# A mixture-of-experts layer with a gated linear recurrence on one core: blocks queued while the router still runs, rows scattered by expert

## The chip, the cores and the metric

One core of one Trainium2 chip runs the whole kernel in one launch. The metric is the device time of a run in microseconds (us). Engines are called as in the profile: PE (TensorE; PEld its weight loads), DVE (VectorE), ACT (ScalarE), POOL (GpSimd) and SP (SyncE, which here only issues DMAs); PEq, SPq and so on are their sequencers.

## The reference

The input x is 4 batches of 1024 tokens of 128 values. Two branches read the same normalised tokens.

```python
xn = layernorm(x)
gate_x, gate_a = sigmoid(block_diag(xn, ig_w) + ig_b), sigmoid(block_diag(xn, ag_w) + ag_b)
log_a = -8 * gate_a * softplus(a_param);  a = exp(log_a)
normed = xn * gate_x * sqrt(clip(1 - exp(2 * log_a), 1e-7))
p = clip(shifted cumprod(a over time), 1e-7);  h = p * cumsum(normed / p)
logits = xn @ gate_w + gate_b          # 8 experts
top 2, softmax over the 2
y_e = (silu(((xn @ w1 + b1) * (xn @ w2 + b2)) @ wg + bg)) @ w3 + b3     # 128 -> 256 -> 256 -> 128
out = x + h + sum over the two experts of weight * y_e
```

## The kernel before

**Preparation.** Tokens are taken in 8 chunks of 512 (`CHUNKS`, 4 tiles of 128 each). DVE makes the statistics of a chunk (L663 to L670) and normalises half of it (L636 to L640), ACT the other half (L510); PE transposes (L953) into `xnT` and makes the router's logits (L944). `route` on DVE (L645) adds the bias and finds the top two. Only when all 8 chunks are routed does DVE rank the tokens by expert (L690 to L735), and then, with PE, list them: one-hot matrices times token numbers (L783 to L792, L989 to L995), from which `tab` is built (L800 to L822), a table of the rows to fetch and to write for each of `NBLK` = 39 blocks of 256 tokens of one expert. The normalised rows go to DRAM in one DMA (`xn_rows`, L311). ACT and POOL split every expert's weights into a high and a low float32r part (L503, L431). ACT also makes the gates (L551) and the powers and roots of the decay (L560 to L573).

**The blocks.** Each of 39 blocks runs through all engines, which work on neighbouring blocks at the same time (`step` of each engine; `has(k)` means that block j+k exists). PE: S1 (12 products of 256 columns with w1 and w2, high and low parts, L1022 to L1024), the transposes of the next block (L1045), S2 of the block before (12 products with wg), S3 of the one before that (14 products of 128 columns with w3 and the bias, L1066 to L1069), and one transpose of the recurrence (L1074). ACT: x1 (L582), xh (L586), act with Silu (L592), zh (L597), y (L603), sh (L608), h (L611). DVE: z (L872), the weights `wsel` of the block's rows (L885), the low parts xl, zl and sl (L887, L895, L898), a copy of `tab` (L892), and for 32 blocks one 128-token piece of the recurrence (`recur`: a maximum L851, a scan L855, a copy L859). POOL: two indirect gathers of rows (L450) and two indirect scatters of results into `expert_rows` (L479) per block. SP copies the block's weights within SBUF, 2 x 512 KB (L328, L337). Loops are of `BODY` = 4 blocks with `FIRST` = 4 blocks ahead of them and 3 behind; PE and SP load the experts' offsets into registers once per body. Beside the first blocks DVE runs four scans of 1024 columns (`clips`, L836) and, with POOL, four multiplies (`inputs`, L843, L458).

**The end.** When every scatter has landed (L356) SP fetches both result rows of all tokens in 8 DMAs of 512 KB (L360); DVE adds them (L923 to L929) and SP writes the output in 4 DMAs (L365).

Of the kernel before, what the change touches and what calls it, by code (L numbers as in the profile page):

```python
# [40 lines left out]
BODY = 4  # L41
# [11 lines left out]
ROW = P + TOPK  # L53
DUMP = TOPK * TOK
CHUNKS = 8
CT = NC // CHUNKS
YCHUNKS = 4
YT = NC // YCHUNKS
PADT = TIME + 1
HALF = TOK // 2  # L60
WARM = 20
LN_EPS, CLIP = 1e-5, 1e-7
FIRST = 4
LAST = FIRST + NC
TABLEN = NBLK + 8


def place(t):

    return t + t // TIME + 1  # L70


class At:
# [21 lines left out]

    def slot(self, k, n):
        return (self.u + k) % n
# [16 lines left out]
def steps(eng, step, peeled_before, peeled_after, beside={}):  # L114

    for j in peeled_before:
        step(At(j // BODY, j % BODY))
        if j in beside:
            work, parts = beside[j]
            for part in parts:  # L120
                work(part)
    with eng.Fori(0, (LAST - FIRST) // BODY) as base:
        for u in range(FIRST, FIRST + BODY):
            step(At(base, u))
    for j in peeled_after:
        step(At(j // BODY, j % BODY))


def build(nc, x, ig_w, ig_b, ag_w, ag_b, a_param, gate_w, gate_b, w1, b1, w2, b2, wg, bg, w3, b3, out):
    ctx = ExitStack()  # L130
    with ctx:
# [5 lines left out]

        rows_dram = nc.dram_tensor("xn_rows", (TOK, ROW), F32).ap()
        ys_dram = nc.dram_tensor("expert_rows", (DUMP + NT * P, P), F32).ap()

# [20 lines left out]
        gate_bias = sb("gate_bias", [P, 2])  # L161
        apar = sb("apar", [P, 1])
        spt = sb("spt", [P, 8])
        one = sb("one", [P, 1])
        sp8 = sb("sp8", [P, 3])
        rw = sb("rw", [P, E])
        rb = sb("rb", [P, E])
        iota = sb("iota", [P, P])
        token = sb("token", [P, TOPK * NC], F16)
        dump = sb("dump", [P, NT])  # L170
        st6 = sb("st6", [P, CT, 6])
        mv = sb("mv", [P, NC, 2])
        var = sb("var", [P, NC])
        std = sb("std", [P, NC])
        rstd = sb("rstd", [P, NC])
        shiftx = sb("shiftx", [P, NC])
        topf = sb("topf", [P, TOPK, NC])
        gap = sb("gap", [P, NC])
        egap = sb("egap", [P, NC])
        below = sb("below", [P, E * NC])  # L180
        tcount = sb("tcount", [P, E])
        tint = sb("tint", [P, E], I32)
        tiles = sb("tiles", [P, E])
        tend = sb("tend", [P, E])
        shift = sb("shift", [P, E])
        fa = sb("fa", [P, TOPK * NC], F16)
        fb = sb("fb", [P, TOPK * NC], F16)
        NB = 8
        ohA = sb("ohA", [P, 2, NT, NB], F16)
        ohB = sb("ohB", [P, 2, P, NB], F16)  # L190
        iotaB = sb("iotaB", [P, P, NB], F16)
        zeros = sb("zeros", [P, TOPK * NT], F16)

        eoff, eoff3 = (sb(name, [1, NBLK + 2 * BODY], I32) for name in ("eoff", "eoff3"))
        tab = sb("tab", [P, TABLEN, 4 * HALVES], U32)
        stage = sb("stage", [P, RING, 4 * HALVES], U32)
# [5 lines left out]
        sl = sb("sl", [P, KF, BLK], F32R)  # L202
        wsel = sb("wsel", [P, RING, HALVES])
        wprod = sb("wprod", [P, HALVES, TOPK])
# [4 lines left out]
        def behind(width):  # L209
# [6 lines left out]
        y = behind(RING * BLK)  # L216
        lst = y[:, 0:4 * NT].rearrange("p (k m) -> p k m", k=4)
        tok1 = y[:, 4 * NT:(4 + TOPK) * NT].rearrange("p (k m) -> p k m", k=TOPK)
        y = y.rearrange("p (s h f) -> p s h f", s=RING, h=HALVES)
        hb = behind(2 * P).rearrange("p (s q) -> p s q", s=2)  # L220

        early = ohB[:].rearrange("p r v c -> p (r v c)").bitcast(F32)
        mask, pose = (early[:, n * TOPK * NC * E:(n + 1) * TOPK * NC * E].rearrange("p (k c e) -> p k c e", k=TOPK, e=E)
                      for n in range(2))
        ends, eidx = early[0:1, 0:NBLK * E].rearrange("p (m e) -> p m e", e=E), early[0:1, NBLK * E:NBLK * (E + 1)]
        spare, at_col = mult[:], 0
        biasr = behind(BCOLS)[0:E, :]
        bias_m, bias_l = (behind(P // 2).bitcast(BF16)[0:E, :] for _ in range(2))
        raw = [t[:, n * WCOLS:(n + 1) * WCOLS] for n in range(3) for t in (gx, decay)] + [behind(WCOLS) for _ in range(2)]
        topi = behind(E * NC)  # L230
        posE = topi.rearrange("p (e c) -> p e c", e=E)
        topi = topi.bitcast(U32).rearrange("p (c e) -> p c e", e=E)
        upto = behind(E * NC)
        logit = upto.rearrange("p (c e) -> p c e", e=E)
        top = below[:].rearrange("p (c e) -> p c e", e=E)
        hmask = below[:, 0:HEADS * HW].rearrange("p (h j) -> p h j", h=HEADS)
        pos, posi, posa, posb = (below[:, n * TOPK * NC:(n + 1) * TOPK * NC] for n in range(4))
        posi, posa, posb = (t.bitcast(I32) for t in (posi, posa, posb))
        maskM = ohA[:].rearrange("p r m c -> p (r m c)").bitcast(BF16)[:, 0:E * NC].rearrange("p (e c) -> p e c", e=E)
# [6 lines left out]
        s_rows, s_yin, s_xback, s_out = sem("s_rows"), [sem(f"s_yin{g}") for g in range(YCHUNKS)], sem("s_xback"), sem("s_out")  # L246
        s_gath = [sem(f"s_gath{i}") for i in range(RING)]
        s_scat = [sem(f"s_scat{i}") for i in range(RING)]

        s_dve, s_pool, s_attn, s_hb = sem("s_dve"), sem("s_pool"), sem("s_attn"), sem("s_hb")  # L250
# [34 lines left out]
        def _(sp):  # L285
# [23 lines left out]
            for i in range(2):  # L309
                sp.wait_ge(s_xn[i], NC // 2)  # L310
# [800 lines left out]
```

## Time and profile before

| what | us |
|---|---|
| median of 3 runs | 336.98 (334.55 to 339.01) |
| the profiled execution | 336.25 |
| its span, first to last instruction | 334.5 |
| busy: PE, DVE, ACT, POOL | 247.0, 234.6, 207.5, 214.6 |

The span covers preparation, blocks and end. Register, branch, semaphore and DMA-issuing instructions are not counted as busy, so an engine that mostly issues DMAs is less idle than its busy share says. Recorded durations of neighbouring instructions overlap a little: what an instruction really takes of its engine is read from one start to the next.

### The profile page before, as it was taken

To read this page: it belongs to the slowest core of one execution; us is meant where nothing else is said; L and a number is where in the kernel's file an instruction comes from. 1 tells how busy PE (TensorE), PEld (TensorE's weight loads), DVE (VectorE), ACT (ScalarE), POOL (GpSimd) and SP (SyncE) were. 2 spreads that over 40 slices of the span, in tenths; PEclk is the share of its full clock that TensorE was granted. 3 is DMA by queue.
4 is the path that set the end of the run, shared out by engine and by line. 5 is a ranking of instruction groups with operands and counts; after the bars stand their busy time and mean duration, and the time that the engine had idled before them with its cause. 6 is when DMAs were issued, how large, how long until landed. Compare 5 with 4: busy or idle time off the path is not lost.

```text
span 334.5 us, 6824 instructions
## 1 busy us (share of the span) xinstructions
PE 247.0 (74%) x1812; PEld 223.3 (67%) x1814; DVE 234.6 (70%) x800; ACT 207.5 (62%) x477; POOL 214.6 (64%) x209
## 2 busy tenths in 40 slices
PE   0798469189455998997979989989899897884000
PEld 0698124165344998997979989979799896783000
DVE  6999989898589477575775776667586675446074
ACT  2688928792283487786867778767687776562000
POOL 8357987202889477777777777777777777645000
PEclk9999999655898799999999999999999999996555
DMA  7895000990184487775886777677586786692699
GB/s 189 239 300 159 3 0 0 212 233 1 40 282 154 136 288 259 251 266 209 287 245 239 252 291 250 233 248 276 201 301 233 246 287 185 179 277 83 182 290 296
DMA packets 51470, 69.44 MB, mean 208 GB/s; under 512 B 11297, under 2 KB 37953, under 8 KB 51457
## 3 DMA queue, kind: packets, MB, share of 16 engines
q1 hardware_dynamic: 45744, 58.96, 52.1%
q0 software_dynamic: 4992, 10.31, 13.4%
q10 hardware_dynamic: 720, 0.02, 0.1%
q8 instruction: 5, 0.08, 0.1%
q14 instruction: 9, 0.07, 0.1%
HBM read 18.88 MB, written 9.34 MB: 84 GB/s over the span
## 4 chain that ended last, share of the span: by engine, by line
DVE 23%; POOL 21%; PE 18%; issue 18%; DMA 11%; ACT 4%; SPq 3%; POOLq 1%; DVEq 0%; ACTq 0%
POOL rows L450 10%; POOL expert_rows L479 10%; DMA rows<-xn_rows,stage 5%; PE bank L1022 4%; PE bank L1024 3%; PE bank L1023 3%; DMA rows<-xn_rows,tab 3%; SPq L360 3%; DMA xnT<-expert_rows 2%; PE bank L995 2%; DVE st L663 2%; DVE xnT L836 2%; DVE mult L657 1%; PE bank L1045 1%; DVE shiftx L638 1%
## 5 line engine op out<-in xcount | busy, mean ns | idle before, releaser
L479 POOL DMA_INDIRECT expert_rows<-rows,stage x64 | 66.2, 1035 | 22.3 <-issue 18.0
L450 POOL DMA_INDIRECT rows<-xn_rows,stage x64 | 63.5, 992 | 19.5 <-issue 18.3
L1022 PE MATMUL bank<-xh,w 128*128 128x256 f32 x156 | 48.2, 309 | 9.7 <-DVE xl L887 9.7
L592 ACT ACTIVATE rows<-bank,bst 128x256 f32<-128x256 f32 x78 | 32.7, 470 | 30.5 <-PE bank L1024 30.5
L895 DVE TENSOR_TENSOR zl<-rows,zh 128x512 fp32r<-128x512 f32 x39 | 27.1, 695 | 34.9 <-ACT zh L597 34.8
L1022 PE MATMUL bank<-zh,wgs 128*128 128x256 f32 x156 | 47.3, 303 | 0.9 <-DVE zl L895 0.9
L1066 PE MATMUL bank<-w3t,sh 128*128 x156 | 42.9, 275 | 6.3 <-issue 4.1
L898 DVE TENSOR_TENSOR sl<-rows,sh 128x512 fp32r<-128x512 f32 x39 | 27.0, 692 | 27.7 <-ACT sh L608 27.7
L1024 PE MATMUL bank<-xl,w 128*128 128x256 f32 x156 | 45.1, 289 | 0.0
L1023 PE MATMUL bank<-xh,w 128*128 128x256 f32 x156 | 45.1, 289 | 0.0
L1024 PE MATMUL bank<-zl,wgs 128*128 128x256 f32 x156 | 44.1, 283 | 0.0
L1023 PE MATMUL bank<-zh,wgs 128*128 128x256 f32 x156 | 43.9, 281 | 0.0
L1067 PE MATMUL bank<-w3t,sh 128*128 x156 | 43.6, 279 | 0.0
L1068 PE MATMUL bank<-w3t,sl 128*128 x156 | 43.4, 278 | 0.0
L582 ACT ACTIVATE rows<-bank,bst 128x256 f32<-128x256 f32 x78 | 32.7, 470 | 12.7 <-PE bank L1024 10.6
L1022 PEld LDWEIGHTS bank<-xh,w 128*128 128x128 f32 x156 | 30.7, 197 | 10.5 <-issue 6.0
L872 DVE SCALAR_TENSOR_TENSOR rows<-bank,bst,rows 128x256 f32<-128x256 f32 x78 | 34.0, 477 | 4.3 <-ACT rows L582 4.3
L1066 PEld LDWEIGHTS bank<-w3t,sh 128*128 128x128 f32 x156 | 30.7, 197 | 7.4 <-issue 7.4
L450 POOL DMA_INDIRECT rows<-xn_rows,tab x14 | 19.5, 1395 | 23.5 <-DVE tab L822 19.5
L603 ACT ACTIVATE rows<-bank,wsel 128x128 f32<-128x128 f32 x78 | 24.4, 363 | 12.6 <-PE bank L1069 11.3
L1023 PEld LDWEIGHTS bank<-xh,w 128*128 128x128 f32 x156 | 30.7, 197 | 0.0
L1068 PEld LDWEIGHTS bank<-w3t,sl 128*128 128x128 f32 x156 | 30.5, 196 | 0.0
(185 smaller groups left out, 694.6 us busy)
## 6 DMA issues: line engine op xcount, KB each, us to landing
w<-wt SPq DMA_DIRECT2D x39, 512.0 KB
wgs<-wt SPq DMA_DIRECT2D x39, 512.0 KB
xn_rows<-rows SPq DMA_DIRECT2D x1, 2080.0 KB, 12.6
rows<-L_attn_x SPq DMA_DIRECT2D x8, 256.0 KB, 6.2
gx<-expert_rows SPq DMA_DIRECT2D x4, 512.0 KB, 7.0
xnT<-expert_rows SPq DMA_DIRECT2D x4, 512.0 KB, 7.2
out<-mult SPq DMA_DIRECT2D x4, 512.0 KB, 5.9
gx<-L_ffn_w SPq DMA_DIRECT2D x9, 128.0 KB, 3.6
```

The source lines that it names most:

```text
L450: g.indirect_dma_start(out=xg[:, at.slot(k, RING), h, :], out_offset=None, in_=rows_dram, in_offset=bass.IndirectOffsetOnAxis(ap=idx[:, h: ...
L479: g.indirect_dma_start(out=ys_dram, in_=y[:, at.slot(-3, RING), h, :], in_offset=None, out_offset=bass.IndirectOffsetOnAxis(ap=row[:, HALV ...
L582: a.activation(x1s[:, f, :], p_x1[:, f * BLK:(f + 1) * BLK], ACT.Identity, bias=bst[:, at.slot(0, RING), f:f + 1]).then_inc(s_x1, 1)
L592: last = a.activation(act[:, f, :], p_s2[:, f * BLK:(f + 1) * BLK], ACT.Silu, bias=bst[:, at.slot(-1, RING), 2 * KF + f:2 * KF + f + 1])
L872: last = v.scalar_tensor_tensor(z[:, f, :], p_x2[:, f * BLK:(f + 1) * BLK], bst[:, at.slot(0, RING), KF + f:KF + f + 1], x1s[:, f, :], ALU ...
L895: v.tensor_tensor(zl[:], z, zh[:].bitcast(F32), ALU.subtract).then_inc(s_zl, 1)
L1022: t.matmul(dst, w_hi, hi, start=start, stop=False)
L1023: t.matmul(dst, w_lo, hi, start=False, stop=False)
L1024: return t.matmul(dst, w_hi, lo, start=False, stop=stop)
L1066: t.matmul(to, sh[:, k, slots], w3t[:, 2 * k, bass.ds(e, P)], start=k == 0, stop=False)
L1067: t.matmul(to, sh[:, k, slots], w3t[:, 2 * k + 1, bass.ds(e, P)], start=False, stop=False)
L1068: t.matmul(to, sl[:, k, slots], w3t[:, 2 * k, bass.ds(e, P)], start=False, stop=False)
```

## The change

Only the core of the diff stands below. In words, by part:

- **Routing by chunk.** `route(g)` now also makes masks; PE counts ranks within the chunk with 5 small products (`ranks`), DVE adds a running count per expert and has each row's slot at once (`place_rows`). POOL scatters every token row, with its tags (the difference of the top two logits, token row, expert), twice into `slot_rows` in DRAM: 64 indirect DMAs of 128 rows, as chunks get ready. The one-hot listing, `tab` and the `xn_rows` DMA are gone.
- **Queue of blocks.** After chunk 4 the full blocks known so far are queued, the rest after chunk 8 (`enqueue`, `table`, `UPDATES`). SP brings a block's rows by one plain DMA (`bring_rows`) instead of POOL's two gathers. PE still waits for the last table before block 0.
- **Preparation reordered.** The weights' low parts go from POOL to DVE (`lows`), as does the multiply of the gate (`gated`); 3 raw buffers instead of 8; the gates use Tanh instead of Sigmoid; all four roots come before block 0 on ACT.
- **In the blocks.** PE multiplies `sh` with the high and low part of w3 in one product of 256 columns: 10 products instead of 14. ACT reads the high half, DVE adds the low half times the weight (two more DVE instructions). ACT has one more small Tanh (`wtanh`), DVE a small scaling, POOL four small instructions (`weigh`: is this block the row's first expert, its weight and its output row) and 2 scatters; 8 accumulating DMAs on POOL add x to the recurrence's result. DVE's `recur` shrinks to the scan; `clips`, `holds` and `inputs` are done by quarters of a batch beside 24 blocks. `BODY` is 8, POOL's loop is unrolled.
- **The end.** SP fetches results in 16 DMAs of 256 KB: the first four chunks when 23 blocks are scattered, the next three and the last when the blocks that hold their rows are (counts that DVE works out, `last_blocks`). All of these are issued after SP's last weights. DVE adds chunk by chunk (`add_rows`, 16 adds of 512 columns), ACT issues 8 output DMAs.

```diff
-BODY = 4
+BODY = 8
-FIRST = 4
+FIRST = 7
+LOOPED = FIRST + NC - BODY
+UPDATES = (4, CHUNKS)
...
+            def bring_rows(at, k):
+                sp.wait_ge(s_ready, at.plus(k + 1))
...
+                    sp.wait_ge(s_xl, at.plus(k - 3))
+                    if not at.static or at.plus(k - 4) >= FIRST:
+                        sp.wait_ge(s_lead, at.plus(k - 3))
+                sp.dma_start(xg[:, i, :, :], rows_at(slots_dram, of_block)).then_inc(s_xg[i], 16)
...
+            for n in range(CHUNKS):
+                pool.wait_ge(s_route, n + 1)
+                for c in range(n * CT, (n + 1) * CT):
+                    for k in range(TOPK):
+                        g.indirect_dma_start(out=slots_dram, in_=rows[:, c, :], in_offset=None,
...
+            def weigh(k):
+                pool.wait_ge(s_xg[s], k // RING * 16 + 16)
+                pool.wait_ge(s_wtanh, k - RING + 1)
+                own.mark(g.tensor_scalar(flag[:], routed[:, :, 3:4], of[:, k:k + 1], -2.0, ALU.is_equal, ALU.mult))
+                own.mark(g.tensor_tensor(both[:], routed[:, :, 0:2], flag[:].broadcast_to((P, HALVES, 2)), ALU.mult))
+                own.mark(g.tensor_tensor(pairs[:, s, :, :], both[:], routed[:, :, 0:3:2], ALU.add))
+                own.mark(g.tensor_copy(idx[:, k % BODY, :], pairs[:, s, :, 1]))
+                pool.sem_inc(s_lead, 1)
+            for j in range(NBLK):
+                if FIRST <= j + 4 < NBLK:
+                    weigh(j + 4)
+                pool.wait_ge(s_y, j + 1)
                 for h in range(HALVES):
+                    g.indirect_dma_start(out=ys_dram, in_=y[:, at.slot(0, RING), h, :], in_offset=None,
...
+                    pool.wait_ge(s_h, (n + 1) * CT + 1)
+                    g.dma_start(acc[:, part, :], xr[:, part, :], accum_op=ALU.add).then_inc(s_xadd[n], 16)
...
+                        eng.wait_ge(s_lead, at.plus(1))
+                    a.activation(wtanh[:, at.slot(0, RING), :], pairs[:, at.slot(0, RING), :, 0], ACT.Tanh, scale=0.5).then_inc(s_wtanh, 1)
+                if at.static and at.plus(0) == 0:
+                    rows_free(eng, 0, 3)
...
+                        last = v.scalar_tensor_tensor(to, p_y[:, h * BLK + P:(h + 1) * BLK], wsel[:, at.slot(-2, RING), h:h + 1], to,
+                                                      ALU.mult, ALU.add)
...
+            for g in range(CHUNKS):
+                route(g)
+                if g == CHUNKS - 1:
+                    gated(3)
+                for n in STATS[g]:
+                    stats(n)
+                if g in UPDATES:
+                    table(UPDATES.index(g))
+                place_rows(g)
+                if g + 2 < CHUNKS:
+                    inverse(g + 2)
+                if g == 2:
+                    softplus()
+                if g + 1 in UPDATES:
+                    enqueue(UPDATES.index(g + 1))
+                for e in LOWS[g]:
+                    lows(e)
+                if g in (3, 4, 6):
+                    gated((3, 4, 6).index(g))
+            table(len(UPDATES) - 1)
...
-                            t.matmul(to, sh[:, k, slots], w3t[:, 2 * k, bass.ds(e, P)], start=k == 0, stop=False)
-                            t.matmul(to, sh[:, k, slots], w3t[:, 2 * k + 1, bass.ds(e, P)], start=False, stop=False)
-                            t.matmul(to, sl[:, k, slots], w3t[:, 2 * k, bass.ds(e, P)], start=False, stop=False)
+                            t.matmul(both.rearrange("p (q c) -> p q c", q=2), sh[:, k, slots], w3t[:, 2 * k:2 * k + 2, bass.ds(e, P)],
+                                     start=k == 0, stop=False)
+                            t.matmul(high, sl[:, k, slots], w3t[:, 2 * k, bass.ds(e, P)], start=False, stop=False)
```

## Rows read from the trace of the kernel before

**Rows 1.** Busy time by stage: stage and length in us, then engines, clock, DMA
```profile
0.00:92.72 92.72, 60.40 (x236) 41.48 (x238) 79.09 (x308) 58.42 (x94) 53.41 (x58) 0.87 0.47 124
131.38:295.22 163.84, 148.36 (x1276) 144.40 (x1276) 107.46 (x396) 118.08 (x309) 123.71 (x123) 1.00 0.72 246
307.25:334.50 27.25, 0.00 (x0) 0.00 (x0) 10.53 (x9) 0.00 (x1) 2.26 (x2) 0.50 0.89 236
```

**Rows 2.** Chain of waits that ended last, by engine (the page's part 4)
```profile
DVE 23%; POOL 21%; PE 18%; issue 18%; DMA 11%; ACT 4%; SPq 3%; POOLq 1%; DVEq 0%; ACTq 0%
```

**Rows 3.** POOL in order of time: start us, us, instruction, idle before
```profile
199.06 0.98 POOL L450 DMA_INDIRECT rows<-xn_rows,stage  x1 [0.30 <-issue]
...
204.26 1.00 POOL L450 DMA_INDIRECT rows<-xn_rows,stage  x1 [0.30 <-issue]
```

**Rows 4.** PE in order of time: start of S3, of S1, of the next S1
```profile
200.81 0.23 PE L1066 MATMUL bank<-w3t,sh 128*128 x1
...
202.29 0.37 PE L1022 MATMUL bank<-xh,w 128*128 128x256 f32 x1
...
206.90 0.36 PE L1022 MATMUL bank<-xh,w 128*128 128x256 f32 x1
```

**Rows 5.** DVE in order of time, one block's step
```profile
121.33 0.69 DVE L898 TENSOR_TENSOR sl<-rows,sh 128x512 fp32r<-128x512 f32 x1 [0.63 <-ACT sh L608]
121.94 0.28 DVE L851 TENSOR_TENSOR decay<-decay,xnT  x1
122.14 0.87 DVE L872 SCALAR_TENSOR_TENSOR rows<-bank,bst,rows 128x256 f32<-128x256 f32 x2
122.93 0.47 DVE L855 TENSOR_TENSOR_SCAN rows<-decay,gx 128x128 f32 x1
123.32 0.13 DVE L885 CUSTOM_DVE_ANT_0 wprod<-rows,stage 128x2 f32<-128x2 f32 x1
...
123.46 0.42 DVE L887 TENSOR_TENSOR xl<-bank,xh 128x256 fp32r<-128x256 f32 x1
```

**Rows 6.** Who waited for whom: us in total, times, longest us
```profile
DVE zl L895 <- ACT zh L597: 34.8, 37, 1.9
...
PEld bank L1066 <- issue: 7.4, 6, 2.3
```

**Rows 7.** DVE in order of time, preparation: statistics of two chunks, routing, small steps
```profile
11.38 0.86 DVE L663 BATCH_NORM_STATS2 st<-rows 128x6 f32<-128x128 f32 x4
...
13.67 0.86 DVE L663 BATCH_NORM_STATS2 st<-rows 128x6 f32<-128x128 f32 x4
...
34.09 0.17 DVE L648 TENSOR_TENSOR mult<-bank,rb 128x32 f32<-128x32 f32 x1
...
35.26 0.17 DVE L648 TENSOR_TENSOR mult<-bank,rb 128x32 f32<-128x32 f32 x1
...
48.00 0.19 DVE L712 TENSOR_SCALAR tint<-tint 128x8 int32<-128x8 int32 x1
...
49.05 0.43 DVE L722 TENSOR_TENSOR mult<-mult,shift 128x256 f32<-128x256 f32 x1
```

**Rows 8.** Instructions grouped by line: busy us, mean ns of one
```profile
L1002 PE MATMUL bank<-sel,ident 128*128 128x512 bf16 x19 | 6.3, 504 | 0.2 <-issue 0.2
...
L573 ACT ACTIVATE mult<-mult 128x1024 f32<-128x1024 f32 x4 | 4.1, 1050 | 4.8 <-DVE mult L827 4.8
...
L573 ACT ACT_TABLE_LOAD x1 | 1.3, 1283 | 0.0
```

**Rows 9.** ACT in order of time: the first transposed chunk is copied out
```profile
11.77 0.58 ACT L515 ACTIVATE xnT<-bank 128x512 f32<-128x512 f32 x1
```

**Rows 10.** DVE and POOL in order of time, a long scan beside a gather
```profile
89.05 2.34 DVE L836 TENSOR_TENSOR_SCAN xnT<-xnT,one 128x1024 f32<-128x1024 f32 x1
...
90.05 2.09 POOL L450 DMA_INDIRECT rows<-xn_rows,tab  x1 [0.30 <-issue]
```

**Rows 11.** DVE in order of time: the last add
```profile
329.45 1.23 DVE L929 TENSOR_TENSOR mult<-mult,gx 128x1024 f32<-128x1024 f32 x1
```

More of the change, by code:

```diff
@@ L94, in has, with scans @@
         return not self.static or 0 <= self.plus(k) < NBLK
+    def scans(self):
+        return not self.static or FIRST <= self.plus(0) < LAST
     def slot(self, k, n):
@@ new lines, in _, with bring @@
+            done = []
+            def bring(at):
+                if at.has(2):
+                    bring_rows(at, 2)
+                if at.has(1):
+                    bring_first(at, 1)
+                if at.has(0):
+                    bring_second(at)
+                if at.static and LOOPED <= at.plus(0) < LOOPED + 2 * RING:
+                    n, i = divmod(at.plus(0) - LOOPED, RING)
+                    if n == 0 and i == 0:
+                        sp.wait_ge(s_until, 1)
+                    done.append(sp.value_load(until[0:1, n, i:i + 1], min_val=16 * HALVES * 5, max_val=16 * HALVES * 10))
+                if at.u % BODY == 1:
+                    load_coming(at)
+                if at.u % BODY == 6:
+                    load_experts(at)
@@ L370, in _ @@
+            for n in range(EARLY):
+                fetch(n)
+            for first, end, counts in ((EARLY, CHUNKS - 1, done[:RING]), (CHUNKS - 1, CHUNKS, done[RING:])):
+                for i in range(RING):
+                    sp.wait_ge(s_scat[i], counts[i])
+                    sp.sem_inc(s_done, 1)
+                for n in range(first, end):
+                    fetch(n)
         @block.gpsimd
@@ L613, in _ @@
             eng.sem_inc(s_h, 1)
-            roots(0)
-            steps(eng, step, range(-1, FIRST), range(LAST, NBLK + 2), beside={-1: (roots, (1, 2)), 0: (roots, (3,))})
+            step(At(-1, BODY - 1))
+            for b in range(BATCH):
+                part = slice(b * TIME, (b + 1) * TIME)
+                eng.wait_ge(s_m1, b + 1)
+                a.activation(mult[:, part], mult[:, part], ACT.Sqrt, scale=-0.25).then_inc(s_mult, 1)
+            a.activation(spt[:, 0:1], one[:], ACT.Silu)
+            steps(eng, step, range(0, FIRST), range(LOOPED, NBLK + 2))
+            orr = out.rearrange("b (c p) h -> p (b c) h", p=P)
+            acc = mult[:].rearrange("p (c h) -> p c h", h=P)
+            for n in range(CHUNKS):
+                eng.wait_ge(s_sum, n + 1)
+                a.dma_start(orr[:, n * CT:(n + 1) * CT, :], acc[:, n * CT:(n + 1) * CT, :]).then_inc(s_out, 16)
+            eng.wait_ge(s_out, 16 * CHUNKS)
         @block.vector
@@ L655, in route @@
                 own.sync()
+                own.mark(v.tensor_tensor(rows[:, part, P], top[:, :, 1], top[:, :, 0], ALU.subtract))
                 for c in tiles_in:
@@ L874, in step @@
                     last.then_inc(s_z, 1)
-                beside(1)
+                if at.scans():
+                    recur(at, batch)
                 if at.has(1):
@@ L907, in _ @@
[L907 to L914 removed]
+                if j == 0:
+                    last_blocks()
+                if j == 1:
+                    for q in range(4):
+                        inputs(0, q)
@@ new lines, in _ @@
+                if j == 2:
+                    for q in range(4):
+                        holds(0, q)
+            eng.sem_inc(s_hb, 1)
+            rows_free(eng, 6, CHUNKS)
+            assert TIME // P == BODY
+            with eng.Fori(0, BATCH - 1) as b:
+                eng.wait_ge(s_clips, b * 4 + 4)
+                eng.wait_ge(s_input, b * 4 + 4)
+                eng.wait_ge(s_holds, b * 4 + 4)
+                for u in range(FIRST, FIRST + BODY):
+                    step(At(b, u), b)
+                    if u < FIRST + 4:
+                        clips(b + 1, u - FIRST)
+                    else:
+                        holds(b + 1, u - FIRST - 4)
+                        inputs(b + 1, u - FIRST - 4)
```

1071 lines of the change are left out of this document (560 added, 511 removed).

## The prediction

> **What bounds the kernel now.** I began with the busy time of each engine by stage, cutting the span where z of block 0 starts (92.72 us), where z of block 7 does (131.38), at z of block 38 (295.22) and at the last y (307.25) [rows 1]. The reader should see three different kernels: a preparation in which DVE is busy 79.09 of 92.72 us while PE idles half the time; 31 equal steps in 163.84 us, 5.285 us each, in which no engine's busy share is above 91%; and an end of 27.25 us without a single product and with the DMA engines at 89%. Between them lie 38.66 us of filling (seven steps) and 12.03 of draining. The chain of waits, grouped by engine, names no single owner [rows 2], so I looked at the steps one engine at a time.
>
> POOL is what a busy share hides. Its step is four indirect DMAs, 199.06 to 204.26 = 5.20 us, each with about 0.30 us of issue in front [rows 3]. Over the stage that is 123.71 busy plus 123 x 0.30 = 160.6 of 163.84 us: 98% [rows 1]. POOL bounds the steps. PE comes next: an undisturbed step of PE, from one S1 to the next, is 202.29 to 206.90 = 4.61 us [rows 4], and six times it stood about 1.2 us for its registers (7.4 in all) [rows 6]. ACT has 118.08/31 = 3.8 us a step, the DMA engines 0.72 x 163.84/31 = 3.8 [rows 1].
>
> **The steps after the change, engine by engine.** *POOL* loses two gathers and keeps two scatters, 2 x 1.30 = 2.6 us. It gains four small instructions on 128 x 2 to 128 x 4 elements; no row shows one on POOL. From below they cost 4 x 0.1 (the like on DVE take 0.14 [rows 5]), from above four port collisions like the scan beside the gather, where 2.34 us of scan let the gather take 2.09 instead of 0.98 [rows 3, 10], so 4 x 1.1 = 4.4. They are far shorter than that scan, so I take 4 x 0.24 plus half a collision of 1.1, some 1.5. The DMA that adds x comes once in four steps at one to four us: 0.3 to 1.1 a step. POOL: 3.3 to 8, taken as 4.6 or less.
>
> *PE* issues four products with their weight loads fewer in S3. S3 with the transpose is now 200.81 to 202.29 = 1.48 us for 15 instructions [rows 4], 0.1 each; four fewer give 0.4, and the 256-column ones give none of it back if the weight load was what paced them, else all. PE: 4.2 to 4.6.
>
> *DVE* I count by starts, since records overlap [rows 5]: sl 0.61, zl the same, z 0.79, scan 0.39, xl 0.4: 2.8 us. The two sums and the copy around `recur` go. Two adds of a low half (128 columns out of PSUM, half of an xl, 0.25 each) bring 0.5, the scaling of weights 0.1: 3.4. In 24 of 31 steps a quarter of `clips` (256 columns of scan, twice 0.39 less overhead, 0.67) or of `holds` with `inputs` (two times 0.33) joins: 4.07. Before each zl DVE waited 34.8/37 = 0.94 us for zh [rows 6]; the inserts lie before or behind that wait and fill part of it. With 0.5 left, 4.6.
>
> *ACT* has a small Tanh more: 3.9. *DMA* adds 256 KB per four blocks, and the 1 MB of weights per block stay: 4.0.
>
> So after the change PE (4.2), DVE (4.1 and a wait) and perhaps POOL stand within half a microsecond of each other. What is late next when the gathers go is the chain z, zh, zl, S2, act, sh, sl, S3 through three engines; I take **4.6 us a step**, with ends 4.2 (PE alone) and 5.3 (POOL not freed). 31 x 4.6 = 142.6, and 3 for six body boundaries becoming three or four (1.2 us each [rows 6], less what is hidden): **145.6** instead of 163.84.
>
> *New waits.* SP's `bring_rows` waits for the queue entry, for xl and for the lead four blocks earlier; behind it in SP's queue lie weights of the next blocks. These conditions are met some three steps before PE needs the rows; 0 to 1 us a step, taken as 0. POOL's `weigh` waits for the rows and for `wtanh` of an old block, with two scatters queued behind; the results' ring of four buffers hides one step of that. ACT's `wtanh` stands first in its step and waits for POOL: x1 is queued behind it and PE's S1 behind that. `weigh` runs four blocks ahead, so nothing is due there unless POOL falls back; then the whole ring stops, which is the first rival.
>
> **Preparation, z(0) at 92.72 now.** DVE bounds it still. Statistics and normalising of a chunk take 13.67 - 11.38 = 2.3 us, the routing's arithmetic from the bias to the last small step 35.26 - 34.09 = 1.17 and the four searches and maxima 0.6 [rows 7]. `place_rows` is four small steps at about 0.2 (0.19 for the one of 128 x 8) [rows 7]: 0.85. The low parts that come from POOL are 1,280 columns per expert: at 0.61 per 512 [rows 5] 1.5 us. Together 6.4 x 8 = 51. The multiply of the gate is 4 x 1.2 = 4.8 (twice 0.61 per 1024), softplus 1.9, the two `enqueue` 3.1 + 3.6 (16 and 18 small steps on 72 columns, at 0.2), the tables 1.2. Sum: 63 to 66. The first transposed chunk is copied out at 11.77 + 0.58 [rows 9], so logits and the first route come at about 13.4, with some 6 us of DVE's work already done: the last table at 13.4 + 65.6 - 6 = 73. What goes is the ranking and the listing that ran after all routing: 19 one-hot products with 6.3 us of PE alone [rows 8].
>
> From the table on: PE's warm-up (20 products of 512 columns at 0.3 to 0.5 [rows 8], 6 to 10, beside DVE's end), transposes, ACT's copy xh, to 80. ACT now makes all four roots ahead of block 0: 4 x 1.05 + a table load of 1.28 + another back to Silu [rows 8] = 6.8 us. If they lie beside the router they cost nothing; if they are last, z(0) comes at 88. **z(0) at 88**, ends 82 and 96.
>
> POOL's 64 scatters begin at the first route, about 18.7, with the 1.30 us of [rows 3] each: 18.7 + 83.2 + 3.5 to land = 105.4, behind z(0). Early blocks need only the first four chunks; block 7 would come at 88 + 37 = 125, while POOL has 105.4 + about 9 for its first leads: covered by 10 us, as long as the scatter with its issue stays under some 1.45. The seven filling steps were 38.66; I take **37**, with ends 33 and 42, since clips of batch 0, `last_blocks` and the first inputs and holds are on DVE there.
>
> **End.** Drain 12.03 stays 12. Of the 27.25 us behind it, 0.89 x 27.25 = 24 us were DMA [rows 1], as all 4 MB of fetches stood behind the last scatter. By the counts, the first four chunks are fetched when 23 blocks are scattered and the next three by about block 33, though after SP's last weights; so half or more moves beside the last steps and the drain. What remains: 14 adds of 512 columns at 0.61 = 8.6, and from the last add to the end 334.5 - 329.45 - 1.23 = 3.8 us for the last output [rows 11]: **13**, ends 9 and 20 (all fetches late but overlapped with adds).
>
> **Sum**: 88 + 37 + 145.6 + 12 + 13 = 295.6 of span, 1.75 around it as now (336.25 - 334.5): **297 us** against 336.25. The profiled execution lies 0.2% under the median of 336.98, so no correction. A measurement of this kernel can tell about 2% (7 us) from no change.
>
> **A rule against the change.** What the trace shows: a gather of 0.98 us took 2.09 when DVE's scan with two SBUF inputs ran beside it [rows 3, 10]. The Trainium skill, "SBUF — State Buffer", section "Who interferes with whom", says that a VectorE operation with two SBUF inputs and a GpSimd operation that reads SBUF contend for a shared port, the later one standing until the other is done. By it, each of the four small POOL instructions would wait for whichever zl, sl or holds it meets, up to 4 x 0.61 = 2.4 a step. POOL's step would then be the 5.3 of the first rival; by the row, where scans of 128 columns are shorter than one scatter, half a collision.
>
> **Rivals.**
> - *POOL still bounds at 5.3 us a step* (2.6 + 1.1 + 1.6 of small instructions in collision, or an x-adding DMA that holds it). For it: 98% now, and every small instruction reads SBUF. Against: half the descriptors are gone. 88 + 40 + 167.3 (31 x 5.3 and 3) + 12 + 13 + 1.75 = **322**.
> - *Everything is hidden and PE bounds* at 4.2. For it: PE's back-to-back step of 4.61 shows that the other engines can keep up with it for whole steps. Against: DVE's inserts. 88 + 34 + 133 + 12 + 12 + 1.75 = **281**.
> - *Slower: the dispatch starves the blocks.* All 64 scatters run while DVE does statistics and low parts with two SBUF inputs. If each meets one, as the gather in [rows 10], it takes 2.09 + 0.3 = 2.4: 18.7 + 153 + 3.5 = 175, the first leads at 185 where z(7) should be at 125, and 60 us come on top: **357**. It decides on the side of slower from about 2.08 us per scatter with its issue (337 instead of 297). Against: in the loop they take 1.30 with DVE's sl, zl and xl, of two inputs each, beside them [rows 3, 5].
> - *Slower: Tanh beside Silu changes ACT's table twice a step.* A table load took 1.28 us [rows 8]; two per step put ACT at 3.9 + 2.6 = 6.5 less overlap, about 6.3: 31 x 1.7 more than the forecast, **354** with the filling steps. Against: the kernel uses Tanh for the gates as well, and nothing in the trace shows the pair. The Trainium skill, "ScalarE: Activation LUTs", section "Table sets: the hidden batching unit", says that one set is active at a time and a function outside it costs a reload.
>
> **How the numbers follow.** Forecast 0.54, its own range 288 to 308 (steps 4.4 to 4.9, z(0) 85 to 93); POOL's bound 0.20; all hidden 0.17; dispatch 0.05; tables 0.04. Range: from 279, just under the PE-bound case, to 320, which takes in most of POOL's, leaving out some 0.08 below and at the top of these and the 0.09 of the slower ones. Faster by over 2% (under 330): forecast, POOL's bound and PE's, 0.91 less 0.04 for several upper ends together: 0.87. Slower by over 2%: dispatch and tables, 0.08 with what mixes short of them. Within 2%: 0.05.
>
> **What would show it.** Right if z(0) lies at 85 to 93, z(7) to z(38) is 136 to 152, no table load stands in the loop, POOL's sum of busy and issue falls below 90% of the steps and the end behind the last y is under 17 us. A step near 5.3 with idle time before POOL's small instructions says the first rival; PE at 4.2 without waits the second; x1 waiting long for `wtanh` before block 12, the third. The forecast is wrong if SP's row fetches arrive late because weights stand ahead of them, or if z(0) waits on something other than DVE's list (a fetch of raw weights into only three buffers, the roots). The clock granted to PE, 0.87 over the preparation now [rows 1], would show an unprepared PE.

## The result and the profile after

The changed kernel takes **317.73 us** (median of 4 runs, 317.58 to 318.62) against 336.01 for the kernel before on the same chip: ratio 0.945, 95% interval 0.938 to 0.952. It is faster, but by 18 us where 39 were forecast. The profiled execution has a span of 315.70 us where the sum gave 295.6.

Busy time by stage, cut at z of block 0, of block 7 and of block 38; columns as in [rows 1]:

```profile
0.00:92.81 92.81, 50.70 (x212) 30.77 (x213) 69.36 (x367) 59.99 (x95) 66.98 (x88) 0.83 0.55 163
92.81:126.09 33.28, 28.84 (x225) 28.13 (x226) 26.41 (x86) 23.06 (x64) 22.44 (x26) 0.91 0.72 246
126.09:287.44 161.35, 144.47 (x1155) 135.34 (x1153) 124.27 (x315) 114.03 (x342) 116.84 (x192) 0.99 0.78 261
287.44:315.70 28.26, 7.13 (x43) 6.66 (x43) 15.67 (x29) 5.45 (x15) 13.71 (x12) 0.61 0.99 240
```

| part of the span | forecast | measured | difference |
|---|---|---|---|
| start to z(0) | 88 | 92.81 | +4.8 |
| z(0) to z(7) | 37 | 33.28 | -3.7 |
| 31 steps to z(38) | 145.6 | 161.35 (5.205 each) | +15.8 |
| drain, to the end of the last y | 12 | 11.65 | -0.4 |
| end behind the last y | 13 | 16.61 | +3.6 |

```profile
298.48 0.61 DVE L1044 SCALAR_TENSOR_TENSOR rows<-bank,wsel,rows 128x128 f32<-128x128 f32 x2 [1.14 <-ACT rows L711]
```

The line is DVE's last sum for a y, which ends at 299.09. Most of what is missing (15.8 of 20.1 us) lies in the steps: 5.285 us before [rows 1], 5.205 now. In the stage no engine's busy time stands above 90% (91% before). The chain by engine says more than it did in [rows 2]:

```profile
POOL 38%; issue 23%; DMA 3%; POOLq 1%; PE 1%; DVE 1%; ACT 1%
```

One engine owns it now: most of the issue is POOL's as well. The same engine in order of time over one block, where [rows 3] had four DMAs:

```profile
127.46 1.00 POOL L571 DMA_INDIRECT expert_rows<-rows,idx  x1 [0.30 <-issue]
128.46 0.34 POOL L552 TENSOR_SCALAR flag<-rows,of 128x2 f32<-128x2 f32 x1
128.89 0.48 POOL L554 TENSOR_TENSOR both<-rows,flag 128x4 f32<-128x4 f32 x1
129.45 0.20 POOL L556 TENSOR_TENSOR pairs<-both,rows 128x4 f32<-128x4 f32 x1
129.72 0.18 POOL L560 CAST idx<-pairs 128x2 uint32<-128x2 f32 x1
130.77 1.29 POOL L571 DMA_INDIRECT expert_rows<-rows,idx  x1 [0.87 <-POOL idx L560]
132.37 0.99 POOL L571 DMA_INDIRECT expert_rows<-rows,idx  x1 [0.30 <-issue]
133.38 0.34 POOL L552 TENSOR_SCALAR flag<-rows,of 128x2 f32<-128x2 f32 x1
```

From one `flag` to the next 4.92 us, and nothing in it is a wait for another engine. The reader should look at the brackets: a scatter behind a scatter starts 0.30 us after it, the first scatter behind the small instructions 0.87. POOL's groups (busy us, mean ns of one, idle before) give the sum of a mean step:

```profile
L571 POOL DMA_INDIRECT expert_rows<-rows,idx x78 | 82.1, 1052 | 46.9 <-POOL idx L560 23.6 <-issue 21.4 <-DVE rows L1044 1.9
...
L552 POOL TENSOR_SCALAR flag<-rows,of 128x2 f32<-128x2 f32 x32 | 15.5, 484 | 0.4
...
L556 POOL TENSOR_TENSOR pairs<-both,rows 128x4 f32<-128x4 f32 x32 | 13.6, 425 | 2.5
...
L580 POOL DMA_DIRECT2D mult<-L_attn_x x7 | 10.2, 1463 | 0.0
...
L554 POOL TENSOR_TENSOR both<-rows,flag 128x4 f32<-128x4 f32 x32 | 9.7, 304 | 2.7
...
L560 POOL CAST idx<-pairs 128x2 uint32<-128x2 f32 x32 | 8.8, 277 | 2.2
```

Two scatters 2.10, the issue between them 0.30, the start behind the small instructions 0.87, the four small ones 0.484 + 0.304 + 0.425 + 0.277 = 1.49, the gaps between these (0.4 + 2.7 + 2.5 + 2.2)/32 = 0.24: 5.00 us, and the DMA that adds x comes on top in six of the 31 steps. Over the stage POOL's 116.84 busy and 31 x (0.30 + 0.87 + 0.24) of starts and gaps make 160.6 of 161.35 us, over 99%. The waits (us in total, times, longest) show the other end of it: ACT stands for POOL's lead, and DVE for ACT.

```profile
ACT wtanh L679 <- POOLq L562: 45.5, 31, 2.4
DVE rows L1016 <- ACT rows L685: 32.1, 32, 3.4
POOL expert_rows L571 <- POOL idx L560: 23.6, 27, 0.9
```

POOL's queue is full long before the steps. First and last dispatch scatter, and the first scatter of results:

```profile
21.21 1.20 POOL L536 DMA_INDIRECT slot_rows<-rows,posu  x1 [5.95 <-DVE posu L812]
...
111.23 0.96 POOL L536 DMA_INDIRECT slot_rows<-rows,posu  x1 [0.30 <-issue]
...
116.12 0.99 POOL L571 DMA_INDIRECT expert_rows<-rows,idx  x1 [3.93 <-issue]
```

64 scatters in (112.19 - 21.21) = 91 us, 1.42 each where 1.30 were forecast. The end of the chain, and the first of the 16 fetches of results as SP's queue shows it:

```profile
300.50 1.46 POOL expert_rows L571
301.96 1.26 POOLq L147
303.22 8.24 DMA mult<-L_attn_x
311.48 0.70 DVE mult L1006
```

```profile
277.19 5.28 SPq L403 DMA_DIRECT2D wgs<-wt  x2
283.22 0.38 SPq L411 DMA_DIRECT2D gx<-expert_rows  x1
```

The last item is POOL's last accumulating DMA, 8.24 us to land, while the DMA engines are at 99%. No table load stands in the steps: the last one is at 90.71.

### The profile page after: what moved, and what is told of

It reads as the page before. It is cut to its first block, busy times and chain, and to the rows that moved or that the text cites. A ratio compares the mean times of both kernels' runs of the same rounds, so it can differ in the third digit from the quotient of the medians.

```text
span 315.7 us, 6730 instructions
## 1 busy us (share of the span) xinstructions
PE 231.2 (73%) x1632; PEld 200.9 (64%) x1633; DVE 235.7 (75%) x796; ACT 202.5 (64%) x513; POOL 220.0 (70%) x316
## 4 chain that ended last, share of the span: by engine, by line
POOL 38%; issue 23%; DMA 3%; POOLq 1%; PE 1%; DVE 1%; ACT 1%
POOL expert_rows L571 17%; POOL pairs L556 4%; POOL flag L552 4%; POOL slot_rows L536 4%; POOL both L554 3%; POOL idx L560 3%; POOL mult L580 3%; DMA mult<-L_attn_x 3%; POOLq L571 1%; DVE mult L1006 0%; POOLq L147 0%; PE bank L1236 0%; PE bank L1191 0%; PE bank L1193 0%; ACT rows L685 0%
## 5 line engine op out<-in xcount | busy, mean ns | idle before, releaser
L571 POOL DMA_INDIRECT expert_rows<-rows,idx x78 | 82.1, 1052 | 46.9 <-POOL idx L560 23.6
L536 POOL DMA_INDIRECT slot_rows<-rows,posu x64 | 71.8, 1121 | 25.2 <-issue 18.9
L1191 PE MATMUL bank<-zh,wgs 128*128 128x256 f32 x156 | 48.0, 308 | 1.2 <-DVE zl L1036 1.2
L1236 PE MATMUL bank<-w3t,sh 128*128 x156 | 42.4, 338 | 6.2 <-issue 4.0
L1192 PE MATMUL bank<-zh,wgs 128*128 128x256 f32 x156 | 44.6, 286 | 0.0
L1191 PEld LDWEIGHTS bank<-xh,w 128*128 128x128 f32 x156 | 30.2, 194 | 16.9 <-DVE rows L1016 7.4
L679 ACT ACTIVATE wtanh<-pairs 128x2 f32<-128x2 f32 x39 | 8.0, 204 | 45.6 <-POOLq L562 45.5
L1238 PE MATMUL bank<-w3t,sl 128*128 x156 | 34.9, 224 | 0.0
L1191 PEld LDWEIGHTS bank<-zh,wgs 128*128 128x128 f32 x156 | 30.5, 195 | 1.5 <-issue 1.5
L1192 PEld LDWEIGHTS bank<-zh,wgs 128*128 128x128 f32 x156 | 30.6, 196 | 0.0
L1193 PEld LDWEIGHTS bank<-zl,wgs 128*128 128x128 f32 x156 | 30.5, 196 | 0.0
L1193 PEld LDWEIGHTS bank<-xl,w 128*128 128x128 f32 x156 | 30.4, 195 | 0.0
```

The source lines that it names most:

```text
L536: g.indirect_dma_start(out=slots_dram, in_=rows[:, c, :], in_offset=None, out_offset=bass.IndirectOffsetOnAxis(ap=posu[:, c, k:k + 1], axi ...
L571: g.indirect_dma_start(out=ys_dram, in_=y[:, at.slot(0, RING), h, :], in_offset=None, out_offset=bass.IndirectOffsetOnAxis(ap=idx[:, at.sl ...
L1191: t.matmul(dst, w_hi, hi, start=start, stop=False)
L1192: t.matmul(dst, w_lo, hi, start=False, stop=False)
L1193: return t.matmul(dst, w_hi, lo, start=False, stop=stop)
L1236: t.matmul(both.rearrange("p (q c) -> p q c", q=2), sh[:, k, slots], w3t[:, 2 * k:2 * k + 2, bass.ds(e, P)], start=k == 0, stop=False)
```

## The experiments

Theory Q was formed from these rows: POOL's one queue, from its first dispatch scatter to its last, sets the time, and its content is 5 us a block. The rivals stand with each run. All medians, each with the kernel before on the same chip. There were three chips, on which the kernel before took 338.20 (first four rows), 337.28 (next four) and 337.97 us (last four), and 336.01 beside the changed kernel; so a difference of some 2 us between rows of different chips says nothing.

| run | us (range) | ratio to before, 95% |
|---|---|---|
| weigh_dve | 300.99 (300.17 to 301.36) | 0.889 (0.883 to 0.895) |
| weigh_twice | 340.28 (339.19 to 341.40) | 1.009 (1.005 to 1.012) |
| roots_first | 317.65 (317.05 to 320.16) | 0.941 (0.933 to 0.948) |
| adds_earlier | 317.52 (316.18 to 318.70) | 0.938 (0.931 to 0.945) |
| weigh_pairs | 309.99 (308.86 to 313.05) | 0.923 (0.914 to 0.932) |
| dve_w3_old | 304.76 (303.70 to 305.82) | 0.905 (0.899 to 0.912) |
| fetch_sooner | 316.42 (313.04 to 317.38) | 0.937 (0.928 to 0.946) |
| dve_roots | 298.98 (297.70 to 301.28) | 0.887 (0.881 to 0.893) |
| w3_old | 314.98 (313.60 to 320.16) | 0.934 (0.926 to 0.942) |
| no_x_add | 304.29 (303.35 to 305.78) | 0.902 (0.895 to 0.908) |
| dve_roots_adds | 296.79 (294.50 to 297.74) | 0.879 (0.871 to 0.886) |
| dve_roots_adds_fetch | 300.95 (300.15 to 302.20) | 0.893 (0.886 to 0.899) |

**weigh_dve.** POOL's `weigh` and `s_lead` go; what DVE did in seven blocks it does in all.

```diff
-                    if at.static and at.plus(1) < FIRST:
+                        if not at.static or at.plus(1) >= BODY:
+                            eng.wait_ge(s_scat[s], at.quarter(1) * (16 * HALVES) - 16 * HALVES)
                         v.scalar_tensor_tensor(chosen[:], ...
...
-                        eng.wait_ge(s_lead, at.plus(1))
+                    eng.wait_ge(s_xl, at.plus(1))
...
-                if FIRST <= j + 4 < NBLK:
-                    weigh(j + 4)
```

> The four small POOL instructions per block go; DVE works out lead, weight and row with its three instructions in all 39 blocks, not only in the first seven, and ACT's small Tanh waits for DVE instead of POOL. Theory Q (POOL's one queue, from its first dispatch scatter at 21 us to its last scatter at 302, sets the time): the step between z(7) and z(38) falls from 5.2 us to 4.4 to 4.7, where DVE and PE are the next in line, and the time from 317.7 to 296 to 304. Rival R (the round through PE, ACT and DVE sets the step and POOL is only filled up by it): DVE's 0.41 us more per step is not hidden, the step stays at 5.1 to 5.5, the time at 315 to 327.

300.99 us: Q's case. The steps' stage, and the largest wait:

```profile
128.07:272.44 144.37, 137.66 (x1150) 131.53 (x1149) 133.11 (x408) 117.16 (x342) 75.43 (x68) 1.00 0.87 289
```

```profile
POOL expert_rows L548 <- DVE rows L1021: 67.1, 35, 2.7
```

144.37/31 = 4.66 us a step, although DVE has three instructions more. POOL, which waited for nobody, now waits 67 us for results. PE and DVE are at 95% and 92%: the forecast's 4.6 is what the other engines can do once POOL is out of the way.

**weigh_twice.** Two of the small instructions repeated.

```diff
                 own.mark(g.tensor_tensor(both[:], ...
                 own.sync()
+                own.mark(g.tensor_scalar(flag[:], routed[:, :, 3:4], of[:, k:k + 1], -2.0, ALU.is_equal, ALU.mult))
+                own.sync()
+                own.mark(g.tensor_tensor(both[:], ...
+                own.sync()
```

> Two of POOL's four small instructions (flag and both) are done twice, in 32 of 39 blocks. Theory Q: each repeat costs its 0.48 and 0.30 us and twice 0.08 of a gap, 0.94 a block, so 32 x 0.94 = 30 us more: 344 to 350. Rival R: POOL has room, under 322.

340.28, 22.6 more, 0.7 a block. That is the sign and three quarters of the size of Q, under its 344 to 350: POOL had no room. The repeats themselves (first line `flag`, second `both`) took 0.67 and 0.24, and the two instructions behind them met fewer collisions than without them (`pairs` 0.21 in the mean instead of 0.43, `idx` 0.19 instead of 0.28).

```profile
L556 POOL TENSOR_SCALAR flag<-rows,of 128x2 f32<-128x2 f32 x32 | 21.5, 671 | 3.1
...
L558 POOL TENSOR_TENSOR both<-rows,flag 128x4 f32<-128x4 f32 x32 | 7.7, 241 | 2.7
```

With 0.7 us a block more on POOL all that the change had won is gone (ratio 1.009).

**weigh_pairs.** Leads for two blocks behind every second pair of scatters.

```diff
-                if FIRST <= j + 4 < NBLK:
-                    weigh(j + 4)
+                if (j + 4 - FIRST) % 2 == 0:
+                    for k in (j + 4, j + 5):
+                        if FIRST <= k < NBLK:
+                            weigh(k)
```

> POOL works out leads for two blocks behind every second pair of scatters instead of for one behind each; the same instructions in all. Theory Q with a price for the change of kind (the first scatter behind small instructions starts 0.87 us after them, a scatter behind a scatter 0.30): 16 such changes fewer, 16 x 0.57 = 9 us: 306 to 311. Rival (that gap is a wait for the result of the block, not POOL's own): 316 to 319.

309.99, 7.7 less with the same instructions. Between the two blocks there is a smaller gap instead, in the second line's bracket below, so a pair saves 0.57 - 0.27 = 0.30 (16 x 0.30 = 4.8 us); and the four small instructions took 1.36 in the mean instead of 1.49 (32 x 0.13 = 4.2). Two causes of like size, not one; together they would be 9.0. The rival's 316 to 319 did not come: the gap is POOL's own and no wait for the block's result.

```profile
144.60 0.52 POOL L560 CAST idx<-pairs 128x2 uint32<-128x2 f32 x1
145.39 0.30 POOL L552 TENSOR_SCALAR flag<-rows,of 128x2 f32<-128x2 f32 x1 [0.27 <-POOL idx L560]
...
147.37 1.07 POOL L573 DMA_INDIRECT expert_rows<-rows,idx  x1 [0.87 <-POOL idx L560]
```

**no_x_add.** The eight `g.dma_start(acc..., accum_op=ALU.add)` and the waits on them are gone.

> The eight accumulating DMAs are left out, so the output lacks x. Theory Q: each takes 1.46 us of POOL and some 0.3 of issue, seven of them inside the steps and one at the end, so 7 x 1.0 (a step with one took 6.0 instead of 5.0) and 3 to 6 at the end: 304 to 309. Rival (POOL has room for them): 315 to 318.

304.29: 13.4 less, 11.8 in the profiled executions. The output lacks x. The stage of the steps takes 153.71 us instead of 161.35, so 7.6 are of the steps and 4.5 of the drain and end (23.73 instead of 28.26). Six of the DMAs lie in the steps and not seven, as the expectation has it (the seventh is at 298.74, in the drain), so each cost 1.3.

```profile
126.46:280.17 153.71, 142.63 (x1155) 133.76 (x1153) 124.48 (x315) 114.05 (x342) 109.76 (x186) 1.00 0.75 264
280.17:303.90 23.73, 6.53 (x44) 5.89 (x43) 15.57 (x29) 5.47 (x15) 10.84 (x10) 0.65 0.94 260
```

**roots_first.** The loop of four roots stands ahead of `step(At(-1, BODY - 1))` instead of behind it.

> ACT takes the four roots and their table load before its first copy xh, in a gap of 3.7 us where it waits. Both theories have z(0) some 3 us earlier, at about 90. Theory Q: POOL's queue doesn't start earlier, so the time stays at 317 to 318.5. Rival S (the start of block 0 sets what follows): 314.5 to 315.5.

317.65: no change, as Q has it. But z(0) moved by 0.9 us only, from 92.81 to 91.92, and both theories had 3. ACT in order of time:

```profile
82.67 1.28 ACT L725 ACT_TABLE_LOAD   x1
83.97 3.90 ACT L725 ACTIVATE mult<-mult 128x1024 f32<-128x1024 f32 x4
87.77 0.36 ACT L689 ACTIVATE xh<-bank 128x256 fp32r<-128x256 f32 x1
...
91.24 0.84 ACT L685 ACTIVATE rows<-bank,bst 128x256 f32<-128x256 f32 x2 [1.51 <-PE bank L1193]
```

The copy xh now waits for the roots, and x1 for S1 behind it: the wait changed place. So this is a test with 0.9 us and not with 3; z(7) stands at 126.00 against 126.09.

**w3_old.** S3 as before the change, result by ACT alone.

```diff
-                            t.matmul(both..., sh[:, k, slots], w3t[:, 2 * k:2 * k + 2, bass.ds(e, P)], ...
-                            t.matmul(high, sl[:, k, slots], ...
+                            t.matmul(to, sh[:, k, slots], w3t[:, 2 * k, bass.ds(e, P)], ...
+                            t.matmul(to, sh[:, k, slots], w3t[:, 2 * k + 1, bass.ds(e, P)], ...
+                            t.matmul(to, sl[:, k, slots], w3t[:, 2 * k, bass.ds(e, P)], ...
```

> One part of the change undone, the rest left: S3 with 14 products of 128 columns, the result by ACT alone. Theory Q: PE's 0.4 us more and DVE's 0.6 us less per step both lie beside POOL's queue, so the time stays at 316 to 319. Rival R (PE and DVE in the path): 308 to 313 if DVE is, 326 to 331 if PE is.

314.98, with a range of 313.60 to 320.16, below Q's 316 and above both of R's cases: no cost of undoing it, perhaps a small gain, which this run can't tell from nothing. PE's saving was not in the path. Where a gain would come from can be read: POOL's four small instructions took 1.35 us a step in the profiled execution instead of 1.49, and the step 5.08 instead of 5.205.

**dve_w3_old.** The same on top of weigh_dve.

> On top of DVE working out the leads: S3 as before the change, 14 products of 128 columns, and the result by ACT alone, without DVE's two adds. PE gets about 0.4 us a step more, DVE 0.6 less. If PE sets the step now that POOL doesn't: 301 + 31 x 0.3 to 0.4 = 310 to 314. If DVE does: 290 to 297. If both are tied: 299 to 305.

304.76, 3.8 more than weigh_dve: the case of a tie, at its upper end. Once POOL is out of the way the merged product is worth 0.08 us a step (4.74 against 4.66). PE's undisturbed step grew by less than the 0.4 of the expectation, from 4.40 (256.96 to 261.36 in weigh_dve) to 4.57 (259.18 to 263.75), so about half of PE's 0.17 is given back; that DVE's two adds are what gives it back was not tested by itself.

**adds_earlier.** The last two accumulating DMAs one block earlier. The expectation has them ahead of the scatters of blocks 36 and 37; in the run they stand behind these, and the last one was issued at 302.88 instead of 303.22. So it is a weak test.

> The last two of POOL's accumulating DMAs (x onto the recurrence's result) are issued before the scatters of blocks 36 and 37 rather than behind those of 37 and 38. Theory Q: what ends last is the last of these DMAs, at the end of POOL's queue; it is issued some 4 us earlier and the time falls to 312 to 315. Rival (the fetch of the last chunk's results ends as late, as its scatters now come 3 us later): 316 to 319.

317.52: no change. Its chain no longer ends with x but with the fetch of the last chunk, which takes as long:

```profile
297.05 5.79 DMA expert_rows<-rows,idx
...
303.54 8.40 DMA xnT<-expert_rows
```

**fetch_sooner.** `fetch(0)` to `fetch(3)` behind `bring` of blocks 31 to 34.

> SP issues the fetches of the first four chunks' results between the weights of the last eight blocks (behind blocks 31 to 34) instead of behind all weights. If the end is set by DMA traffic (6.8 MB in the last 28 us, at 99%), 2 MB move ahead of it, into steps with 22% to spare: 311 to 315. Theory Q alone (POOL's last scatter, then a fetch that takes what it takes): 316.5 to 318.5.

316.42, between the cases. z(38) to the end is 25.13 us instead of 28.26, but the eight steps from z(30) take 42.47 us instead of 41.01. Half of the 3.1 us was given back there, and with what the steps before lost z(38) comes 2.3 us later.

```profile
247.30:289.77 42.47, 37.65 (x290) 36.26 (x289) 28.20 (x74) 29.64 (x89) 30.89 (x50) 0.92 0.89 284
289.77:314.90 25.13, 6.45 (x43) 5.89 (x43) 15.80 (x29) 5.45 (x15) 13.64 (x12) 0.65 0.85 201
```

**dve_roots.** weigh_dve and roots_first together.

> On top of DVE working out the leads: the four roots ahead of ACT's first copy, as in the run where it brought nothing. Theory Q: with POOL's queue off the path for the steps, what block 0 gains (about 2 to 3 us) reaches the end unless block 7 waits for POOL's 64 dispatch scatters: 298 to 300 against 301. Rival S, that the start never matters: 300.5 to 302.

298.98, 2.0 less than weigh_dve with ranges that meet. z(0) came 2.2 us earlier in the profiled executions (92.29 against 94.49), z(7) 0.3 (127.75 against 128.07). The time lies in Q's case, but the two runs are of different chips and their ratios to the kernel before (0.887 and 0.889) are the same within their intervals. Inconclusive.

**dve_roots_adds.** With it the last two accumulating DMAs ahead of the scatters.

```diff
+                if j >= NBLK - 3 and j < NBLK - 1:
+                    n = j - (NBLK - 3) + CHUNKS - 2
+                    pool.wait_ge(s_h, (n + 1) * CT + 1)
+                    g.dma_start(acc[:, n * CT:(n + 1) * CT, :], xr[:, n * CT:(n + 1) * CT, :], accum_op=ALU.add)...
                 pool.wait_ge(s_y, j + 1)
```

> DVE works out the leads, roots ahead of the first copy, and the last two accumulating DMAs really ahead of the scatters of blocks 36 and 37 (in the earlier run they stood behind these and the last one was issued 0.3 us earlier only). If the last of these DMAs ends the kernel: 294 to 297 against 299. If the traffic of the end does (fetches, output and x at 99% of the DMA engines): 298 to 300.

**296.79 us**, the fastest of all, 21 us under the changed kernel and 41 under the one before (0.879). The time lies in the first case, yet it doesn't settle which of the two holds. The run before is of another chip, and its profiled execution stood 2.2 us later already at z(7) (127.75 against 125.59), where both kernels are the same. From z(38) on the gain is 1.5 us (25.64 instead of 27.14); the chain now ends with the last scatter, 6.39 us to land, and the fetch behind it, 8.06, with the DMA engines without a pause:

```profile
125.59:269.56 143.97, 137.77 (x1150) 131.79 (x1149) 132.96 (x409) 117.19 (x342) 75.54 (x68) 1.00 0.88 291
269.56:295.20 25.64, 6.79 (x50) 5.92 (x48) 15.60 (x30) 5.54 (x15) 11.65 (x10) 0.67 1.04 271
```

**dve_roots_adds_fetch.** With it also the early fetches.

> As the one before, and the first four chunks' results are fetched between the last weights. In the run with POOL's queue the steps gave back 2.3 of the 3.1 us that the end won. Here the steps' DMA share is 0.87, with less to spare: if traffic as a whole sets steps and end together, 297 to 299, no better than without; if the end alone is bound by it, 293 to 296.

300.95, 4 us worse than without; both cases missed. The end won 2.3 us (23.38 instead of 25.64), the last steps lost 6.3: the same six steps up to z(38) take 32.71 us, 243.11 to 275.82, where the kernel without early fetches needed 26.42 at a DMA share of 0.91. PE was busy 27.65 of them, at a granted clock of 0.95 instead of 1.00, and nearly all the rest it waited for a DMA that SP issues behind the fetches, `bst` of 4 KB (last line: us in total, times, longest).

```profile
243.11:275.82 32.71, 27.65 (x224) 26.90 (x223) 22.88 (x73) 22.45 (x67) 14.70 (x14) 0.95 0.95 297
275.82:299.20 23.38, 6.89 (x50) 6.01 (x49) 15.40 (x29) 5.53 (x15) 11.65 (x10) 0.69 0.83 205
```

```profile
PE bank L1173 <- DMA bst<-ball: 5.1, 3, 3.4
```

## Why the prediction was right in its direction and wrong in its size

- **The step of POOL** is the one that failed: "3.3 to 8, taken as 4.6 or less". It is 5.0 and, with the DMA that adds x, 5.2. The mis-sized term is the two scatters, 2.6 in the forecast and 2.10 + 0.30 + 0.87 = 3.27 measured: the sum had taken 1.30 for each DMA from [rows 3], where every DMA follows a DMA; behind computed rows that price doesn't hold. No term at all stood for the gaps between the dependent small instructions, 0.24. x costs 7.6/31 = 0.25 a step, under the 0.3 to 1.1. These 0.9 us, less some 0.3 by which x was oversized, are the 0.6 us by which each step missed: 18.8 us in 31 steps, 15.8 behind the 3 that the sum had set aside for the boundaries of the bodies.
- **The four small instructions**: 1.5 forecast, 1.49 measured, in part by luck. Undisturbed they take 0.92 (0.34 + 0.20 + 0.20 + 0.18) where 0.96 were taken. Of the 0.57 on top, where 0.55 were taken for collisions with DVE, 0.13 is none: in six steps `flag` runs beside POOL's own DMA that adds x (1.05 at 179.72, the DMA from 178.80 to 180.30). Beside DVE it is 0.44.
- **The choice of the likeliest case.** By the prediction's own terms POOL was at 2.6 + 1.5 and 0.3 to 1.1 for x, 4.4 to 5.2, so "4.6 or less" took x near its lower end; that put it level with PE and DVE with their waits (4.6). The first rival, POOL at 5.3 and 322 us, is what happened, within 4 us; it had 0.20. Its step was right for other reasons than it gave: the idle time lies behind the small instructions and not before them, and x holds POOL for 0.25 a step and not 1.1. Its total came close as its errors offset each other: z(0) and the end came to 8 us more than it had, the filling and the steps to 13 us less. Of the prediction's own signs z(0), the missing table loads and the end (16.61, under 17) came; the steps (161, not 136 to 152) and POOL's share (over 99%, not under 90%) did not.
- **The port.** In the Trainium skill, "SBUF — State Buffer", section "Who interferes with whom", the later of two instructions at the shared port stands until the other is done. The trace agrees. Of the 128 small instructions 45 are stretched away from the DMA that adds x, and nearly all of them end within 0.06 us of the end of a DVE instruction with two inputs in SBUF that was running when they began, like `pairs` below (134.79 and 134.73). Beside DVE's sum for y, which reads one input from PSUM, they keep their time, like `both`.

```profile
133.54 0.59 DVE L1044 SCALAR_TENSOR_TENSOR rows<-bank,wsel,rows 128x128 f32<-128x128 f32 x2
133.80 0.20 POOL L554 TENSOR_TENSOR both<-rows,flag 128x4 f32<-128x4 f32 x1
134.06 0.67 DVE L1049 TENSOR_TENSOR sl<-rows,sh 128x512 fp32r<-128x512 f32 x1
134.08 0.71 POOL L556 TENSOR_TENSOR pairs<-both,rows 128x4 f32<-128x4 f32 x1
```

What is lost is the rest of that one DVE instruction, and only one or two of a block's four meet one: 0.44 a step in the mean, not the 2.4 of four whole instructions of DVE.
- **What comes next** was right in the step and wrong in one term. With POOL's instructions gone the step is 4.66, 4.6 forecast, and PE's undisturbed one 4.40 in weigh_dve, within 4.2 to 4.6. PE's S3 with the transpose fell from 1.48 [rows 4] to 151.41 to 152.71 = 1.30 in the changed kernel, so the merged product saves 0.2 and not 0.4.
- **z(0)** at 92.81 instead of 88: the first route came at 15.62, not 13.4, and the last table at 79.05, not 73. The warm-up products (78.76 to 84.85) lie between the table and the first transposes, not beside DVE's end. The 1.17 us for the routing's arithmetic run from one chunk's bias to the next one's and hold the searches already, which the sum adds once more as 0.6; the route of a chunk, which now makes masks too, took 15.62 to 17.44 = 1.82, so the two made up for each other by luck. The late z(0) cost nothing that these runs show: POOL's queue had been full since 21.21, and 0.9 us less in roots_first changed nothing.
- **z(0) to z(7)**: 33.28, shorter than forecast, and z(7) at 126.09 against 125. The third rival did not come in its size: dispatch scatters took 1.42 each, not 2.4. But the 10 us by which the sum had them covered were gone. They began at 21.21, not 18.7, and with 0.12 more each the first lead, of block 7, came at 125.2 where the sum gives 114.4. ACT took it at 125.27, straight behind its own work, and already the next one late, with a wait for POOL:

```profile
125.27 0.20 ACT L679 ACTIVATE wtanh<-pairs 128x2 f32<-128x2 f32 x1
...
129.99 0.20 ACT L679 ACTIVATE wtanh<-pairs 128x2 f32<-128x2 f32 x1 [0.20 <-POOLq L562]
```

So from block 8 on the dispatch stands in the path, as the head of POOL's queue. That rests on these rows and on the chain; no run changed the dispatch.
- **Tables.** The fourth rival did not come: no load stands behind 90.71. Sqrt and the return to Silu took 1.28 us each, as in [rows 8].
- **The end**: the fetches of results were to move beside the last steps. They did not: they lie behind SP's last weights, which were issued at 277 to 283, so all 4 MB came in the last 32 us. The DMA engines are at 99% there, which speaks for traffic as the bound of the end. Moved ahead in two runs, the first 2 MB took from the steps 2.3 of the 3.1 us that the end won, and 6.3 where it won 2.3.

## What to carry to other kernels

Where an engine's step is a list of DMAs, a DMA replaced by small computations on the same engine is not priced by their durations: count a gap for each dependent pair and a late start for the DMA behind them, and measure both from that engine's rows in order of time. When the sum puts two engines within half a microsecond, the one whose price has no row decides, so its upper end is the forecast to beat. Traffic moved out of a saturated end is not free in the stage that takes it: here a stage with a DMA share of 0.78 gave back 2.3 of 3.1 us, and one of 0.87 lost 6.3 for 2.3.

## What the runs showed of the hardware that was not expected

- An indirect DMA on POOL starts 0.87 us after a small instruction that made its rows, 0.77 us after the end of DVE's add that it waited for (202.61 to 203.38 in weigh_dve), and 0.30 us after another DMA. A wait alone doesn't make the difference: the first dispatch scatter had waited 5.95 us for DVE's `posu`, which ended at 20.90, and started 0.31 us later, at 21.21. What does was not separated.
- Instructions of 2 to 4 elements per partition on POOL, 0.18 to 0.34 us undisturbed, took up to 0.8 us beside DVE's instructions with two inputs in SBUF, 0.44 us a step in all, and ended when these did.
- In the changed kernel 256 KB took 5.1 to 6.7 us to land in the medians of x, fetches and outputs, and 8.24 for the last DMA that adds x (8.40 for the last fetch in adds_earlier), with outputs, fetches and scatters in flight together.
